# Counting equal sources in the source chain, and another order in the sum by source

**Profiler page.** The page is one execution under the profiler, slowest core; times in us unless marked ns, Lnnn a source line. Parts: engine busy times, 40 slices in busy tenths (PEclk is TensorE's granted clock), DMA queues, the critical chain, the costliest instruction groups (busy, mean ns, idle before and its releaser), DMA issues. The chain is left out here.

```text
span 6998.2 us, 99802 instructions
## 1 busy us (share of the span) xinstructions
PE 4918.3 (70%) x24601; PEld 3377.0 (48%) x24601; DVE 4501.1 (64%) x12625; ACT 2899.7 (41%) x6395; POOL 3602.1 (51%) x3498
## 2 busy tenths in 40 slices
PE   0688865685766757846644377769999978878665
PEld 0465654543435435435423376656666634444333
DVE  4455546897888778869766588856666623367443
ACT  0556654262543533635520055546666523333000
POOL 4677755573472652741555644531101167755777
PEclk9989987897988979969876577779999989999887
DMA  2356445834626528426414556646666556689544
GB/s 75 129 173 126 123 138 192 251 92 138 199 86 196 151 68 237 124 85 218 142 57 140 172 139 153 152 133 256 257 250 261 228 175 214 209 290 335 151 149 137
DMA packets 818722, 1189.53 MB, mean 170 GB/s; under 512 B 119484, under 2 KB 414796, under 8 KB 818350
## 3 DMA queue, kind: packets, MB, share of 16 engines
q1 hardware_dynamic: 424828, 715.18, 31.5%
q0 software_dynamic: 135760, 223.88, 12.9%
q10 hardware_dynamic: 257860, 247.47, 10.3%
HBM read 576.54 MB, written 617.28 MB: 171 GB/s over the span
## 5 line engine op out<-in xcount | busy, mean ns | idle before, releaser
L1374 POOL DMA_INDIRECT source_rows<-hp_table,idxE x980 | 979.9, 1000 | 456.7 <-issue 295.6
L2675 DVE TENSOR_TENSOR sage_gw<-sage_ring,invdeg 128x1024 f32<-128x1024 f32 (+1 forms) x147 | 153.8, 1046 | 600.0 <-DMA sage_ring<-r_x_table,sage_srcI 304.7
L2341 POOL COPY sagen_x_kept<-sagen_rx 128x512 f32<-128x512 f32 x98 | 95.4, 1012 | 834.3 <-DVE sagen_fin L2428 815.4
L2587 POOL DMA_INDIRECT sage_ring<-hidden_table,idxS x392 | 391.6, 999 | 197.2 <-issue 114.5
L2066 POOL DMA_INDIRECT sum_by_src<-bysrc_rows,accI x196 | 315.6, 1610 | 334.1 <-ACT bysrc_rows L2265 173.2
L2842 PE MATMUL sage_psO<-sage_agg,Wn 128*128 128x512 f32 x784 | 409.3, 626 | 0.0
L1558 POOL TENSOR_TENSOR msg_gw<-source_rows,alpha 128x512 f32 (+1 forms) x147 | 150.4, 1042 | 449.2 <-PE msg_psA L1811 321.4
L2823 PE MATMUL sage_psA<-ident,sage_gw 128*128 128x128 f32 x980 | 163.5, 315 | 272.0 <-DVE sage_gw L2675 271.5
L2749 ACT ACTIVATE sage_new<-sage_psO,bcol 128x512 f32<-128x512 f32 x147 | 101.0, 687 | 603.0 <-PE sage_psO L2842 603.0
L1810 PE MATMUL msg_psA<-ident,msg_gw 128*128 128x128 f32 x980 | 280.8, 319 | 96.7 <-DVE msg_hw L1566 92.9
L2683 DVE TENSOR_TENSOR_SCAN sage_agg<-sage_carried,sage_agg,sage_psA 128x512 f32<-128x512 uint8 x245 | 302.5, 1268 | 69.5 <-PE sage_psA L2823 65.8
(11 more groups left out here) (426 smaller groups left out, 14943.9 us busy)
## 6 DMA issues: line engine op xcount, KB each, us to landing
hp_table<-chain_hp SPq DMA_DIRECT2D x294, 256.0 KB, 2.7
msg_hd<-hp_table SPq DMA_DIRECT2D x294, 256.0 KB, 2.9
hp_table<-msg_rows ACTq DMA_DIRECT2D x245, 256.0 KB, 5.1
r_x_table<-sagen_rx SPq DMA_DIRECT2D x98, 512.0 KB, 2.6
hidden_table<-sagen_h0row SPq DMA_DIRECT2D x98, 512.0 KB, 6.3
hidden_table<-sagen_h1row SPq DMA_DIRECT2D x98, 512.0 KB, 4.3
hidden_table<-sage_rows ACTq DMA_DIRECT2D x98, 512.0 KB, 4.2
msg_extra<-x_of_dst_T SPq DMA_DIRECT2D x147, 256.0 KB, 4.3
```

The source lines that it names most:

```text
L1374: pool.indirect_dma_start(out=rows[:, m * K4 + k, :], out_offset=None, in_=c.HP[l], in_offset=bass.IndirectOffsetOnAxis(ap=column(c.idxE, ...
L2587: pool.indirect_dma_start(out=ring[b][:, k, :], out_offset=None, in_=table, in_offset=bass.IndirectOffsetOnAxis(ap=column(srcI if s == 0 e ...
```

**Timings so far.**

| what | value |
|---|---|
| time, median of 3 runs | 6992.56 us (6991.76 to 6997.39) |
| profiled execution: its own time, and span | 6999.95 us, 6998.2 us |
| VectorE busy over the span | 4501.1 us (64%) |
| GpSimd busy over the span | 3602.1 us (51%) |
| source chain, stretch 190 to 992 us: busy TensorE, VectorE, ScalarE, GpSimd | 632.15, 396.41, 469.59, 567.52 us |
| sum by source, stretch 4042 to 4665 us: the same | 478.41, 491.73, 335.70, 315.62 us |

**Reference program.**

```python
def _L2_gnn_ref(node_feats, edge_index, nbr_w, self_w, b):
    src = edge_index[0]
    dst = edge_index[1]
    nbr_features = node_feats[dst]
    nbr_sum = jax.ops.segment_sum(nbr_features, src, num_segments=node_feats.shape[0])
    nbr_msg = jnp.tanh(nbr_sum @ nbr_w + b)
    self_msg = node_feats @ self_w
    return self_msg + nbr_msg

h = jnp.maximum(_layernorm(x, axis=-1), 0.0)
x = x + _L2_gnn_ref(h, edge_index, L2_gnn_nbr_w, L2_gnn_self_w, L2_gnn_b)
```

**Change tried.** The destinations of the scatters depend on the edge sources alone. `targets` with its constants and one more broadcast load of the source row moves into `source_chain`, on VectorE between the second and the third leaky step of a group. In `sum_by_source` VectorE makes the scales of a step before it adds the node rows of the last step, builds `same` after the scans, and ScalarE takes the square roots of the next step before the last row copy of this one.

```diff
@@ source_chain
+        sbc, dup, off = each("sbc", [P, MAC]), each("dup", [P, K4]), each("off", [P, K4])
...
             fetch(node_group(NM, 0))
+            pool.iota(spareI[:], pattern=[[0, d.EM], [P, K4]], base=d.NP, channel_multiplier=1).then_inc(S("spare"), 1)
+            pool.memset(upper[:], 0.0).then_inc(S("upper_clear"), 1)
+            pool.wait_ge(S("upper_clear"), 1)
+            pool.affine_select(out=upper[:], in_=upper[:], compare_op=ALU.is_ge, fill=1.0, base=0,
+                               pattern=[[-1, MAC]], channel_multiplier=1).then_inc(S("upper"), 1)
...
             def body(gb, ahead, after):
+                for g, b in gb:
+                    sp.wait_ge(S("sbc_used"), g + 1)
+                    sp.sem_inc(S("sp_pass"), 1)
+                    sp.dma_start(sbc[b][:], spread_row(c.srcRow, g)).then_inc(S(f"s_in{b}"), 16)
                 table(gb, 1, "st")
...
+            def targets(gb):
+                for g, b in gb:
+                    v.wait_ge(S(f"s_in{b}"), (g - b) * (16 // FLY) + 16)
+                    v.wait_ge(S("dup"), g + 1)
+                    for k in range(K4):
+                        last = v.scalar_tensor_tensor(out=junk[:, k, k * P:], in0=sbc[b][:, k * P:],
+                                                      scalar=c.srcF[:, bass.ds(g * K4 + k, 1)], in1=upper[:, 0:MAC - k * P],
+                                                      op0=ALU.is_equal, op1=ALU.mult, accum_out=dup[b][:, k:k + 1])
+                    last.then_inc(S("dup"), 1)
+                for g, b in gb:
+                    v.wait_ge(S("dup"), g + 2)
+                    v.sem_inc(S("sbc_used"), 1)
+                    v.scalar_tensor_tensor(out=off[b][:], in0=dup[b][:], scalar=0.5, in1=chunk(none, g, K4),
+                                           op0=ALU.is_gt, op1=ALU.max).then_inc(S("off"), 1)
+                for g, b in gb:
+                    v.wait_ge(S("off"), g + 1)
+                    v.tensor_tensor(dup[b][:], off[b][:], chunk(spareF, g, K4), ALU.mult).then_inc(S("away"), 1)
+                for g, b in gb:
+                    v.wait_ge(S("away"), g + 1)
+                    v.tensor_tensor(chunk(c.accI, g, K4), dup[b][:], chunk(c.srcF, g, K4), ALU.add).then_inc(S("acc"), 1)
...
                 leaky(gb, 2)
+                targets(gb)
                 leaky(gb, 3)
@@ sum_by_source, gpsimd (and the iota, memset and affine_select go)
             def adds(g, b):
-                pool.wait_ge(S("acc"), g + 1)
                 pool.wait_ge(S("summed"), g + 3)
@@ sum_by_source, sync
-                    sp.wait_ge(S("sbc_used"), g + 1)
+                    sp.wait_ge(S("same"), g + 1)
                     sp.sem_inc(S("sp_pass"), 1)
                     sp.dma_start(sbc[b][:], spread_row(c.srcRow, EM - 1 - g)).then_inc(S(f"s_in{b}"), 16)
@@ sum_by_source, vector (targets and its constants go)
+                last_scales(edges(m))
+                scales(lnn, nodes(m))
                 if m:
                     with_rows(m - 2)
-                last_scales(edges(m))
-                scales(lnn, nodes(m))
-                for g, b in edges(m):
-                    same_source(g, b)
                 for g, b in edges(m):
                     to_whole_run(g, b)
                 for g, b in edges(m):
-                    targets(g, b)
+                    same_source(g, b)
@@ sum_by_source, scalar
-            for m in starts:
-                some = nodes(m)
-                for n, j in some:
+            def roots(m):
+                for n, j in nodes(m):
                     lnn.root(act, j, n)
                 for g, b in edges(m):
                     ln.root(act, b, g)
+
+            roots(0)
+            for m in starts:
+                some = nodes(m)
                 for g, b in edges(m):
                     edge_norm(g, b)
...
                 for g, b in edges(m):
+                    if b or g == EM - 1:
+                        roots(m + 2)
                     act.wait_ge(S("summing"), g + 3)
```

More of the change, by code:

```diff
@@ L762, in source_chain @@
         prod = st.enter_context(nc.sbuf_tensor(f"{S.tag}_prod", [P, K4, D], F32))
+        sbc, dup, off = each("sbc", [P, MAC]), each("dup", [P, K4]), each("off", [P, K4])
+        upper = st.enter_context(nc.sbuf_tensor(f"{S.tag}_upper", [P, MAC], F32))
+        spareI = st.enter_context(nc.sbuf_tensor(f"{S.tag}_spareI", [P, d.EM, K4], I32))
+        spareF, none = (st.enter_context(nc.sbuf_tensor(f"{S.tag}_{n}", [P, d.ET], F32)) for n in ("spareF", "none"))
+        junk = st.enter_context(nc.sbuf_tensor(f"{S.tag}_junk", [P, K4, MAC], F32))
         jobs = PoolJobs(st, nc, c, S, 4)
@@ L890, in body @@
                 first_scores(ahead)
+            v.sem_inc(S("sbc_used"), FLY)
+            v.sem_inc(S("dup"), 1)
+            v.tensor_scalar(none[:], c.srcF[:], 0.0, None, ALU.is_lt).then_inc(S("spare_off"), 1)
             norm_first(node_group(NM, 0))
             norm_last(node_group(NM, 0))
+            v.wait_ge(S("upper"), 1)
+            v.wait_ge(S("spare"), 1)
+            v.tensor_tensor(spareF[:], spareI[:].rearrange("p m k -> p (m k)"), c.srcF[:], ALU.subtract).then_inc(S("spare_off"), 1)
+            v.wait_ge(S("spare_off"), 2)
             residual(node_group(NM, 0), False)
@@ L2035, in sum_by_source @@
         sbc, same = each(2, "sbc", [P, MAC]), each(2, "same", [P, K4, MAC])
[L2036 to L2040, removed]
         ln, lnn = Norm(st, nc, S, "ln", 2), Norm(st, nc, S, "lnn", 4)
@@ L2068, in adds @@
                                             oob_is_err=True, compute_op=ALU.add).then_inc(S("put"), 16)
[L2070 to L2075, removed]
             for m in starts:
@@ L2132, in _ @@
             v.sem_inc(S("same"), 2)
-            v.sem_inc(S("sbc_used"), 2)
             v.sem_inc(S("y"), 4)
@@ L2177, in same_source @@
                 last.then_inc(S("same"), 1)
[L2179 to L2195, removed]
             def with_rows(m):
```

**Estimate beforehand.** The prediction took ScalarE's late normalization to bind every second block before, and the scatter chain after. Its sum was 6992.6 - 50 (sum by source) + 8 (source chain) = 6950 us; it forecast 6951 us, range 6926 to 6984.

**Effect.** Run time went down by 0.82%.

The changed kernel takes 6934.55 us (median, 6929.83 to 6941.73) against 6992.16 us (6988.66 to 6997.39): ratio 0.9918, 95% interval [0.9901, 0.9935], so 57.6 us are saved. The profiled execution has a span of 6930.1 us.

A forecast was written before the change was run, and what follows sets the result against it.

The forecast's parts named there:

- the late scales: Sum by source: ScalarE starts a pair's normalization up to 4.0 us late because VectorE makes its scales after the node rows.
- takes the counting off VectorE: Sum by source: with the scales made first, removing the counting was expected to stop ScalarE binding; about 50 us saved together.
- The chain of scatters binds at once: Sum by source: once ScalarE stops binding, the untouched scatter chain sets the pace, limiting the saving to about 50 us.
- Near 11.6 us a block, about 50 us saved, no more: Sum by source: 512 edges take near 11.6 us, 49 blocks about 565 us; 618 less 565 gives about 50 us.
- every scatter: Sum by source: each scatter waits for the one before to land; four issues of 1.562 us, then about 4.3 us.
- 8 us in the source chain: Source chain: the price of the moved counting and its loads, 0.7 us on each of 12 groups.
- mostly absorbed: Source chain: counting near 11 us in a gap of 8.43 us; the 2 to 3 us overrun mostly costs nothing.
- what the broadcast loads or slower issues add: Source chain: GpSimd waits only 1.65 us before fetching again, so this extra comes through, 0.7 us on each of 12 groups.
- The strongest other side: Source chain: VectorE's loop has no slack, 132 us lost against 50 saved, ending near 7075 us; chance of slower 0.08.

**Why the prediction was right, and where its terms were off.**

The forecast was 6951 us with a range of 6926 to 6984; 6934.55 us were measured. The direction, the stage that pays and the stage that costs were right. Both terms of the sum were too small: 50 us saved where the profiles show 74, and 8 us paid where they show 19 to 24. The errors partly cancel, so that the forecast came within 17 us is in part luck.

**The main cause.** The gain comes from the new order in the sum by source, not from moving the counting. VectorE made the scales of a pair of blocks only after adding the node rows of the last pair, which wait for TensorE's last products; ScalarE's normalization then began 3.7 us late in every pair (88.5 us in 24 waits before, 0.6 us after), and its pair took 25.1 us, the pace of the scatters, instead of 21.0 us. With the new order alone, the counting left where it was, the scatters' stretch fell from 617.0 to 549.8 us and the kernel took 6914.87 us, ratio 0.9901 [0.9885, 0.9918]. With the counting moved alone and the old order kept, the stretch stayed at 616.7 us and the kernel was slower than before, 7007.02 us, ratio 1.0028 [1.0017, 1.0039]. The prediction named the late scales as the reason, and was right; it also credited "takes the counting off VectorE" with a part, which alone brings nothing. The work saved turned into 129 us more waiting on VectorE before the node rows (235.1 against 106.1 us). The new order is three moves (the scales, the square roots that they need, the scans before the 0/1 matrix), which were only run together; that the scales with their square roots carry the gain is read from the wait that vanished, and is not shown by a run of its own.

**"The chain of scatters binds at once": right.** After the change ScalarE's pair takes 21.0 us and two blocks of scatters 22.4 us, ScalarE's last copy starts 32 us before the last scatter, and GpSimd waits for ScalarE 4 times more after the first, for 3.5 us in all (46.1 less 42.6).

**"Near 11.6 us a block, about 50 us saved, no more": the size was off.** It measured 11.2 us a block and 74 us. What waits for a landing is a block of four scatters, as the sum has it, and not "every scatter". The terms named (four issues of 1.562 us, three gaps of 0.30 us, a landing of 4.3 us) add up to 11.45 us; 11.6 us comes out with the mean issue of before, 1.610 us. The landing wait of 4.3 us was taken from the waits before the second block of each pair. After, the mean wait is 4.0 us (single waits from 2.5 to 6.3 us) and the mean issue 1.573 us. Against 11.6 us that is worth 0.4 us on 48 blocks, 20 us. The issues are shorter where the counting is gone: with the old order they took 1.610 us on average with it and 1.566 us without it. Why the landing waits are shorter was not tried; a wait on a landing that is read in one pattern of work is a bound of that pattern, not of the transfer.

**"8 us in the source chain": the mechanism was named, the size was off.** The chain ends 18.8 us later in one profile of the whole change and 23.7 us later in the other. The prediction split the price into the counting, "mostly absorbed", and "what the broadcast loads or slower issues add", put together at 0.7 us for each of 12 groups. The first part is right: with the counting alone, on a constant tile and without loads, the chain ended at 991.6 us (993.3 before) and the kernel took the same time, ratio 0.9997 [0.9987, 1.0006], though the counting takes 9.9 us and its gap had 8.43 us. The second was far too low: with the loads alone and no counting the chain ended at 1017.0 us and the kernel took 7008.49 us, ratio 1.0033 [1.0021, 1.0044]. The loads, 1 MB a group, were issued while the group's last gathers were under way. In the changed kernel VectorE starts on the rows 4.3 to 6.5 us after the last gather's issue from the eighth group on, instead of 1.7 to 2.2 us.

What such a delay costs depends on the group. The landing came late in the first groups too (3.0 to 4.5 us after the issue from the second to the seventh group, where it was 1.7 to 3.4 us), and nothing was lost: from the fourth to the seventh group GpSimd went from its other transfers straight on to the gathers, with 0.30 us between issues, in both kernels, so its own issues set the pace there. From the eighth group on it waits for VectorE to release the input buffers, 1.7 us at most before and 3.6 to 4.9 us after. There a late landing makes VectorE late, VectorE makes the next gathers late, and the delay goes round. From VectorE's start on the seventh group to that on the thirteenth it is 355.0 us before and 380.2 us after, 4.2 us more for each of six groups; up to the seventh the changed kernel was 5.5 us ahead. The prediction had read exactly this wait of GpSimd (1.65 us), but spread a price evenly that falls on half of the groups.

Part of those 25 us, up to 9.5 us, is TensorE's: behind a longer pause the same 32 products of a group run at a lower granted clock (in one group the pause grew from 3.53 to 5.64 us and the products from 5.46 to 6.38 us, with the clock at 0.50). No run separates this part from the wait itself. That the stores of the chain are held up by the loads is not seen: SyncE's waits for their landing were 15.8 us before and 16.2 us after, from 560 to 940 us.

The runs show that it is the moment of the loads that costs: the same loads, issued from SyncE ahead of a group's gathers (in one group at 594.18 us, its gathers from 600.25 us on), leave the chain to end at 996.0 us and the kernel at 6911.35 us, against 1017.0 us and 6934.38 us when they are issued into the gathers. The Trainium skill (DMA: Bandwidth & Descriptors, section "Issuing engines are not separate DMA queues") says that transfers issued from the scalar, sync and gpsimd engines end on the same 16 DMA engines and interleave. The runs fit that sentence; that the sharing happens on these engines, and not elsewhere on the way, none of them shows.

**The strongest other side**, that all 11 us of counting show in each of 12 groups and the kernel ends near 7075 us, did not happen: with the counting alone in the chain, the chain ends at 991.6 us and the time is that of before. In the last six groups it costs 5.6 us (360.6 against 355.0 us), which the groups ahead of them give back.

**What it comes to.** Against the kernel before, the order saves 67 us in its stage; taking the counting away as well makes the scatters' stretch 2 to 9 us shorter; the loads of the moved counting cost 19 to 24 us. So the moved counting is a loss as it was built: with the loads alone the kernel is 22.8 us slower than before, with the counting moved and the old order kept 21.4 us slower, and issuing the loads earlier takes 23.0 us off the whole change on the same chip. The new order alone took 6914.87 us against 6934.55 us for the whole change, but each was timed against runs of its own of the kernel before, and their ratios to it, 0.9901 [0.9885, 0.9918] and 0.9918 [0.9901, 0.9935], overlap: this pair alone would not show it. With the loads issued earlier the moved counting costs the chain little (996.0 us against 988.4 to 993.3 us without it), and the kernel takes 6911.35 us, ratio 0.9886 [0.9869, 0.9902], not told apart from the order alone by these intervals.

**What to carry to other kernels.**

Work that looks heavy on an engine is worth moving only if the loop that sets the pace runs through it: here 5.2 us of a pair on VectorE were free in the old order, and a few tiny operations in the wrong place in the order held ScalarE up by 3.7 us. When work moves, its loads move too. Here their price hung on when they were issued and on whether the loop had room: look for the transfer whose landing releases the next step, ask in which stretch of the stage that landing sets the pace, and issue the new loads clear of it.

**What the runs showed of the hardware that was not expected.**

- Four broadcast loads of 256 KB, issued from SyncE while GpSimd's gathers were being issued, moved VectorE's start on the rows from 1.7 to 5.3 us after the last gather's issue in the groups compared above, and from 1.7 to 2.2 us to 4.3 to 6.5 us over the groups from the eighth on. The added loads raised no wait of their own. Issued 6 us ahead of the gathers they left it at 1.7 to 2.1 us.
- Behind a pause of 5.64 us TensorE's granted clock was 0.50 (1.2 of 2.4 GHz) over the next 3 us, and 32 products of 128x128 took 6.38 us; the same products took 3.8 us in the groups of the kernel before with pauses of 2.5 to 2.6 us. The length of the pause does not decide it alone: with the loads at another time pauses of 2.2 to 2.5 us were followed by 3.8 us in two groups and by 5.5 us in two others, and pauses near 3.5 us in the kernel with the counting alone by 5.2 to 6.8 us.
- Scatters with add, each block waiting for the one before, left gaps of 2.5 to 6.3 us for the landing in one stage, with the same sizes; the mean was 4.0 us.
- The issue of such a scatter took 1.595 to 1.610 us on average in the four kernels in which VectorE counts in the same stage, and 1.566 to 1.583 us in the four in which it does not. That the counting lengthens the issues is read from this, not tried in another way.
- VectorE's counting in the source chain, 9.9 us in the group read, overlapped with GpSimd's issues without a later end of the chain (991.6 against 993.3 us).
